# Layer 3 feed-forward: low-rank products in row groups over four banks, first bias within gelu, down side a step later; layer 2 feed-forward: transposed input used a step later

## The diff under test

In layer 3 ffn the leading tokens are held four times over (`lead`, 128 columns), and the selector too, so that `rank` gives its two 128x128 products on all 128 partitions in one bank with the 32-column ones. `up` is a plain copy by ScalarE in place of a masked spread over 512 columns by VectorE; each of the four low-rank products of `hidden` takes 32 rows and writes its own bank, behind all four products with `W1`. The bias moves into four gelu activations of 128 columns in place of one of 512. `down_rank` and `down` act two tiles behind `hidden` (one before) and `down_rank` comes first in the step. In layer 2 ffn every piece that uses the transposed tile acts one step later.

```diff
@@ layer2_ffn @@
-    nc, LAG = core.nc, 5
+    nc, LAG = core.nc, 6
...
     def tensor(pe, s):
-        if live(s, 5):
-            t, p = s - 5, 1 - q
+        if live(s, 6):
+            t, p = s - 6, q
...
-        if live(s, 3):
-            hidden(pe, s - 3, 1 - q)
+        if live(s, 4):
+            hidden(pe, s - 4, q)
         if live(s, 2):
             before.x_free(pe, s + NT + late)
             S.x_transpose(pe, s - 2, k["ident"])
...
@@ layer3_ffn @@
-    nc, LAG = core.nc, 4
+    nc, LAG = core.nc, 5
...
-    lead = S.two("lead", [P, 32])
+    lead = [S.sb(f"lead{n}", [P, P]) for n in range(3)]
+    t1, up, t2 = (S.two(n, [P, P]) for n in ("t1", "up", "t2"))
...
-    psX, psO, psA, psB, psH, psD = core.psX, core.psO, *core.bank[4:8]
+    psX, psO, psA, psD = core.psX, core.psO, core.bank[6], core.bank[7]
+    psH = [core.bank[2 + c][:, 0:P] for c in range(CH)]
...
     def rank(pe, t, p):
...
-        nc.tensor.matmul(psA[0:32, 0:P], lead[p][:, :], xT[p][:, :], start=True, stop=True)
-        nc.tensor.matmul(psA[0:32, P:2 * P], k["sel_token"][:, :], xh[p][:, :], start=True, stop=True)
+        nc.tensor.matmul(psA[:, 0:P], lead[t % 3][:, :], xT[p][:, :], start=True, stop=True)
+        nc.tensor.matmul(psA[:, P:2 * P], k["sel_token"][:, :], xh[p][:, :], start=True, stop=True)
         xs = xh[p][:, :].rearrange("p (r j) -> p j r", j=CH)
         for j in range(CH):
-            last = nc.tensor.matmul(psB[32 * j:32 * j + 32, 0:32], k["sel_token"][:, :], xs[:, j, :],
+            last = nc.tensor.matmul(psA[32 * j:32 * j + 32, 2 * P:2 * P + 32], k["sel_token"][:, 0:32], xs[:, j, :],
                                     start=True, stop=True)
...
     def hidden(pe, t, p):
-        pe.wait_ge(t1_done, t + 1)
-        pe.wait_ge(up_done, t + 1)
...
         for c in range(CH):
-            nc.tensor.matmul(psH[:, c * P:(c + 1) * P], k["l3_w1T"][:, c * P:(c + 1) * P], xT[p][:, :],
-                             start=True, stop=False)
-            last = nc.tensor.matmul(psH[:, c * P:(c + 1) * P], k["lora_up"][p][:, c * P:(c + 1) * P],
-                                    t1[p][:, :], start=False, stop=True)
+            nc.tensor.matmul(psH[c], k["l3_w1T"][:, c * P:(c + 1) * P], xT[p][:, :], start=True, stop=False)
+        pe.wait_ge(t1_done, t + 1)
+        pe.wait_ge(up_done, t + 1)
+        for c in range(CH):
+            r = slice(32 * c, 32 * c + 32)
+            last = nc.tensor.matmul(psH[c], up[p][r, :], t1[p][r, :], start=False, stop=True)
...
     def tensor(pe, s):
...
+        if live(s, 5):
+            down_rank(pe, s - 5, 1 - q)
         if live(s, 3):
             rank(pe, s - 3, 1 - q)
-        if live(s, 4):
-            down_rank(pe, s - 4, q)
-            down(pe, s - 4, q)
+        if live(s, 5):
+            down(pe, s - 5, 1 - q)
         if live(s, 2):
             before.x_free(pe, s + NT + late)
             S.x_transpose(pe, s - 2, k["ident"])
+        if live(s, 5):
+            down_last(pe, s - 5, 1 - q)
         if live(s, 3):
             hidden(pe, s - 3, 1 - q)
-        if live(s, 4):
-            down_last(pe, s - 4, q)

     def scalar(act, s):
...
+            nc.scalar.copy(up[p][:, :], psA[:, P:2 * P]).then_inc(up_done, 1)
...
-            nc.scalar.activation(Hd[p][:, :], psH[:, :], ACT.Gelu).then_inc(gelu_done, 1)
+            for c in range(CH):
+                last = nc.scalar.activation(Hd[p][:, c * P:(c + 1) * P], psH[c], ACT.Gelu,
+                                            bias=k["l3_b1"][:, c:c + 1])
+            last.then_inc(gelu_done, 1)

     def vector(dve, s):
...
-            nc.vector.tensor_tensor(t1[p][0:32, :], psA[0:32, 0:P], k["mask_up"][:, :], ALU.mult)\
-                .then_inc(t1_done, 1)
-            nc.vector.tensor_tensor(
-                k["lora_up"][p][0:32, :].rearrange("p (i c) -> p i c", i=CH),
-                psA[0:32, P:2 * P].unsqueeze(1).broadcast_to([32, CH, P]), k["sel_up"][:, :, :], ALU.mult)\
-                .then_inc(up_done, 1)
...
+            nc.vector.tensor_tensor(t1[p][:, :], psA[:, 0:P], k["mask_up"][:, :], ALU.mult).then_inc(t1_done, 1)
```

More of the change, by code:

```diff
@@ L211 @@
           "l3_w1T": [P, HID], "l3_w2T": [P, CH, P], "l3_scale": [P, 1],
-          "lora_up0": [P, HID], "lora_up1": [P, HID],
-          "mask_up": [32, P], "mask_down": [P, P], "sel_token": [P, 32], "sel_up": [32, CH, P],
+          "l3_b1": [P, CH], "mask_up": [P, P], "mask_down": [P, P], "sel_token": [P, P],
           "sel_down": [P, CH, 32]}
@@ L250, in weights @@
         k.update(views)
-    k["lora_up"] = k["lora_up0"], k["lora_up1"]
     k["tg"] = sb("tanh_gates", [P, 8])
@@ L424, in scale @@
         elif i == 8:
-            nc.gpsimd.tensor_scalar_mul(k["mask_up"], k["mask_up"], k["l3_scale"][0:32, :]).then_inc(done, 1)
+            nc.gpsimd.tensor_scalar_mul(k["mask_up"], k["mask_up"], k["l3_scale"]).then_inc(done, 1)
     SCALED = 8
@@ L1623, in small_head_attention @@
     layer = Layer(LAG, tensor, scalar, vector, gpsimd)
-    layer.freed = {4: (qk_read if rotary else q_ready, NT), 5: (sub_done, 2 * NT), 6: (sub_done, 2 * NT),
+    layer.freed = {2: (sub_done, 2 * NT), 3: (sub_done, 2 * NT), 4: (qk_read if rotary else q_ready, NT), 5: (sub_done, 2 * NT), 6: (sub_done, 2 * NT),
                    7: (pt_copied, 2 * NT)}
@@ L1692, in scalar @@
             act.wait_ge(core.filled, FILLED)
-        if live(s, 3):
-            t, p = s - 3, 1 - q
+        if live(s, 4):
+            t, p = s - 4, q
             act.wait_ge(r_done, t + 1)
@@ L1733, in vector @@
             S.bn_second(dve, s - 1)
-        if live(s, 4):
-            t, p = s - 4, q
+        if live(s, 5):
+            t, p = s - 5, 1 - q
             dve.wait_ge(kr_done, t + 1)
@@ L1741, in vector @@
             S.bn_third(dve, s - 1)
-        if live(s, 5):
-            dve.wait_ge(mixed_done, s - 4)
-            S.add_residual(dve, s - 5, mixed[1 - q][:, :], k["half_gate"][:, 6:7])
+        if live(s, 6):
+            dve.wait_ge(mixed_done, s - 5)
+            S.add_residual(dve, s - 6, mixed[q][:, :], k["half_gate"][:, 6:7])
     layer = Layer(LAG, tensor, scalar, vector, gpsimd)
@@ L1761, in layer3_ffn @@
     xT, xh = core.xT_ffn, core.xh
-    lead = S.two("lead", [P, 32])
-    t1 = S.two("t1", [P, P])
-    t2 = S.two("t2", [P, P])
-    down_rows = S.two("down_rows", [P, P])
+    lead = [S.sb(f"lead{n}", [P, P]) for n in range(3)]
+    t1, up, t2 = (S.two(n, [P, P]) for n in ("t1", "up", "t2"))
+    down_rows = [S.sb(f"down_rows{n}", [P, P]) for n in range(3)]
     Hd = core.hid[0]
-    psX, psO, psA, psB, psH, psD = core.psX, core.psO, *core.bank[4:8]
+    psX, psO, psA, psD = core.psX, core.psO, core.bank[6], core.bank[7]
+    psH = [core.bank[2 + c][:, 0:P] for c in range(CH)]
     ab_done, t1_done, up_done, rows_done, h_done, gelu_done, d_done, t2_done, copied = (S.sem(n) for n in (
         "ab_done", "t1_done", "up_done", "rows_done", "h_done", "gelu_done", "d_done", "t2_done", "copied"))
[L1771 to L1776, removed]
     def gpsimd(pool, s):
@@ L1785, in rank @@
         if t == 0:
-            before.free(pe, 4, 5)
+            before.free(pe, 6)
         if t >= 1:
@@ L1799, in hidden @@
     def hidden(pe, t, p):
-        pe.wait_ge(t1_done, t + 1)
-        pe.wait_ge(up_done, t + 1)
         if t == 0:
-            before.free(pe, 6)
+            before.free(pe, 2, 3, 4, 5)
         if t >= 1:
@@ L1819, in down_rank @@
         for j in range(CH):
-            last = nc.tensor.matmul(psD[32 * j:32 * j + 32, 0:P], lead[p][:, :], Hd[p][:, j * P:(j + 1) * P],
+            last = nc.tensor.matmul(psD[32 * j:32 * j + 32, 0:P], lead[t % 3][:, 0:32], Hd[p][:, j * P:(j + 1) * P],
                                     start=True, stop=True)
@@ L1828, in down @@
                              start=(c == 0), stop=False)
-        nc.tensor.matmul(psO[:, 0:P], k["ones_bf"][:, :], k["bias3"][:, P:2 * P],
-                         start=False, stop=False)
+        nc.tensor.matmul(psO[:, 0:P], k["ones_bf"][:, :], k["bias3"][:, P:2 * P], start=False, stop=False)
     def down_last(pe, t, p):
@@ L1834, in down_last @@
         pe.wait_ge(rows_done, t + 1)
-        nc.tensor.matmul(psO[:, 0:P], t2[p][:, :], down_rows[p][:, :], start=False, stop=True)\
+        nc.tensor.matmul(psO[:, 0:P], t2[p][:, :], down_rows[t % 3][:, :], start=False, stop=True)\
             .then_inc(core.o_done, 1)
@@ L1849, in tensor @@
             S.x_transpose(pe, s - 2, k["ident"])
+        if live(s, 5):
+            down_last(pe, s - 5, 1 - q)
         if live(s, 3):
             hidden(pe, s - 3, 1 - q)
-        if live(s, 4):
-            down_last(pe, s - 4, q)
     def scalar(act, s):
         q = s % 2
+        if live(s, 3):
+            t, p = s - 3, 1 - q
+            act.wait_ge(ab_done, t + 1)
+            if t >= 2:
+                act.wait_ge(h_done, t - 1)
+            act.wait_ge(rows_done, t + 1)
+            nc.scalar.copy(up[p][:, :], psA[:, P:2 * P]).then_inc(up_done, 1)
```

(35 more changed lines are left out.)

## The program it belongs to

```python
# layer 2 ffn (DIM 128); x is normalised before, the result is scaled by a gate and added
xr = mu_r * x + (1.0 - mu_r) * x_prev          # x_prev: x one token earlier
xk = mu_k * x + (1.0 - mu_k) * x_prev
r = sigmoid(xr @ W_r.T);  k = xk @ W_k.T
out = r * (square(relu(k)) @ W_v.T)

# layer 3 ffn (D 128, H 512)
lt = x[:, 1:17, :]                             # 16 leading tokens of each sequence
even, odd = lt[:, ::2, :], lt[:, 1::2, :]
m1 = (even[:, :4, :, None] * odd[:, :4, None, :]).reshape(Bx, Hx, Dx)
m2 = (even[:, 4:, :, None] * odd[:, 4:, None, :]).reshape(Bx, Dx, Hx)
h = x @ W1.T + scale * einsum('bsd,bhd->bsh', x, m1) + b1
h = gelu(h)
out = h @ W2.T + scale * einsum('bsh,boh->bso', h, m2) + b2
```

## Baseline

| what | value |
|---|---|
| time, median of 3 (range) | 1178.47 us (1177.41 to 1179.59) |
| profiled execution: time, span | 1178.73 us, 1176.9 us |
| busy share of the span: PE, PEld, DVE, ACT, POOL | 94%, 73%, 75%, 58%, 41% |
| chain that ended last, share of PE | 77% |
| granted clock, 1100 to 1150 us (layer 3 ffn) | 1.00 |
| busy in those 50 us: PE, DVE, ACT, POOL | 50.0, 27.7, 11.4, 6.6 us |
| one step of layer 3 ffn (start of L1791, 1101.17 to 1105.34) | 4.17 us |
| one step of layer 2 ffn (start of L1662's load, 860.17 to 861.79) | 1.62 us |

### Profiler output for the unedited kernel

One profiled execution on the slowest core, in us unless ns is written; L12 is line 12 of the kernel. 1 busy time (PEld: TensorE's weight loads), 2 busy tenths in 40 slices (PEclk: granted clock), 3 DMA queues, 4 the chain that ended last, 5 costly groups with the idle time before them and its releaser, 6 DMA issues.

```text
span 1176.9 us, 32370 instructions
## 1 busy us (share of the span) xinstructions
PE 1105.6 (94%) x11270; PEld 854.1 (73%) x11300; DVE 888.5 (75%) x2931; ACT 676.9 (58%) x1677; POOL 480.9 (41%) x584
## 2 busy tenths in 40 slices
PE   4888999999999999998899989999888999999998
PEld 3766766666666666665577768887777888889998
DVE  3777888888877787633688889997788999945554
ACT  2346777777777767765344468887454666622221
POOL 3665555555554444411344443332335454311110
PEclk9978999999999999999999999999998999989999
DMA  9100000000000000000000000000000000000000
GB/s 341 65 1 1 2 1 2 2 1 2 1 2 2 1 2 1 2 1 1 1 1 2 1 2 3 3 3 2 2 2 2 3 3 3 3 6 20 15 20 19
DMA packets 10465, 16.06 MB, mean 14 GB/s; under 512 B 578, under 2 KB 8771, under 8 KB 9923
## 3 DMA queue, kind: packets, MB, share of 16 engines
q1 hardware_dynamic: 10306, 14.00, 3.4%
HBM read 11.90 MB, written 2.10 MB: 12 GB/s over the span
## 4 chain that ended last, share of the span: by engine, by line
PE 77%; DVE 6%; issue 5%; POOL 5%; ACT 3%; DVEq 0%; ACTq 0%; POOLq 0%
PE banks L752 9%; PE banks L760 7%; PE banks L1449 5%; PE banks L1463 5%; PE banks L771 4%; PE banks L790 4%; PE banks L1436 4%; PE banks L1422 3%; PE banks L1827 3%; PE banks L1807 3%; PE banks L1809 2%; PE banks L1202 2%; POOL hidd L672 2%; PE banks L1177 2%; PE banks L781 2%
## 5 line engine op out<-in xcount | busy, mean ns | idle before, releaser
L170 POOL TENSOR_TENSOR rstd<-var,minus_half 128x1 f32<-128x1 f32 x192 | 107.1, 558 | 256.4 <-DVE var L163 256.4
L752 PE MATMUL banks<-context,AT 128*128 128x128 f32 x1024 | 140.8, 282 | 3.6 <-ACT B L402 2.2
L752 PEld LDWEIGHTS banks<-context,AT 128*128 128x128 f32 x1024 | 127.7, 194 | 9.6 <-issue 8.3
L760 PE MATMUL banks<-B,context 128*64 128x512 f32 x512 | 126.7, 610 | 3.5 <-ACT pack_l_att L813 2.2
L863 POOL TENSOR_TENSOR E<-E,a_rinv 128x512 f32<-128x512 f32 x64 | 66.6, 1062 | 113.6 <-DVE a_rinv L858 113.6
L1515 ACT COPY PT<-banks 128x512 f32<-128x512 f32 x128 | 74.6, 583 | 51.7 <-PE banks L1449 51.6
L834 DVE TENSOR_REDUCE a_rmax<-banks 128x8 f32<-128x512 f32 x64 | 44.2, 692 | 70.9 <-PE banks L771 70.9
L804 ACT COPY T<-banks 128x512 f32<-128x512 f32 x128 | 75.0, 587 | 39.1 <-PE banks L752 39.0
L192 DVE SCALAR_TENSOR_TENSOR residual<-banks,tanh_gates,residual 128x128 f32<-128x128 f32 x128 | 43.1, 337 | 71.6 <-PE banks L1835 54.8
L1386 POOL TENSOR_TENSOR Kd<-QK,pack_others 128x512 f32<-128x512 f32 x64 | 67.2, 1050 | 72.6 <-DVE rmax L1577 70.1
L672 POOL TENSOR_TENSOR hidd<-hidd,f_u 128x512 f32<-128x512 f32 x64 | 81.6, 1275 | 31.4 <-DVE f_u L663 28.8
(11 more groups left out here) (233 smaller groups left out, 3000.9 us busy)
## 6 DMA issues: line engine op xcount, KB each, us to landing
pack_others<-in_others SPq DMA_DIRECT2D x1, 3485.0 KB, 13.1
residual<-in_x SPq DMA_DIRECT2D x8, 256.0 KB, 6.3
context<-in_ctxT SPq DMA_DIRECT2D x8, 256.0 KB, 7.0
pack_l_att<-in_l_att SPq DMA_DIRECT2D x1, 2048.0 KB, 14.4
out_x<-residual SPq DMA_DIRECT2D x16, 128.0 KB, 1.8
pack_l_ffn<-in_l_ffn SPq DMA_DIRECT2D x1, 1664.0 KB, 9.4
pack_first<-in_first SPq DMA_DIRECT2D x1, 324.0 KB, 3.0
row_biases<-in_row_biases SPq DMA_DIRECT2D x1, 1.0 KB
```

The lines of the kernel that those rows point to most:

```text
L170: self.nc.gpsimd.tensor_tensor(n.rstd[t % 2][:, :], n.var[t % 2][:, :], minus_half[:, :], ALU.pow).then_inc(n.rstd_done, 1)
L752: last = self.nc.tensor.matmul(self.psM[j % 2][:, h * P:(h + 1) * P], self.k["AT"][:, 4 * j + h, :], self.core.ctx(t), start=True, stop=True)
L760: last = self.nc.tensor.matmul(self.psM[m % 2][64 * j:64 * j + 64, :], self.core.ctx(t)[:, 64 * b:64 * b + 64], self.k["B"][:, j, q4:q4 + ...
```

## A guess before measuring

TensorE's order of work was taken to bound both places. Layer 3's -4 us and layer 2's -5.5 us, less some 0.5 at its seam, summed to -9 us: 1169.5 us, range 1161 to 1177.

## On the chip

Change in run time: -0.69%.

The changed kernel takes 1170.93 us (median of 5 runs, 1168.03 to 1172.5) against 1178.47 us before (1177.41 to 1179.79): ratio 0.9931, 95% interval 0.9914 to 0.9949, so 0.7% faster. The forecast was 1169.5 us.

A forecast was written before the change was run, and what follows sets the result against it.

The forecast's parts named there:

- Layer 3, net: Layer 3 ffn: gain less what is given back, -0.12 us a step, times 32, -4 us.
- Four row-group products in 0.37 us, a gain of 0.52: Layer 3 ffn's hidden: four low-rank products overlap on different row groups, 0.37 us instead of 0.89.
- Rank and down_rank give back 0.40 us: Layer 3 ffn: fuller rank products hide no narrow ones, array use changes twice a step; +0.40 us on 0.90.
- ScalarE and VectorE stay below TensorE: Layer 3 ffn: VectorE (27.7 of 50 us busy) and ScalarE (11.4, about 1 us a step more) stay below TensorE.
- Seams of layer 3: End of layer 3 ffn: the extra drain step covers the last gelu's wait and costs about nothing.
- Layer 2: 0.20 us a step from a loop of 1.42 us: Layer 2 ffn: transposed-copy wait goes, relu's loop then limits the 1.62 us step; 0.2 us over about 28 steps, -5.5 us.
- Seam of layer 2 at 0.5 us: Seam of layer 2 ffn with the next attention: gives back some 0.5 us of layer 2's gain.
- The other side: Layer 3 ffn: row groups' weight loads follow one another, low-rank products stay 0.86 us, +13 us, 1186 us; chance of slower 0.11.

## Review

### Why the prediction was right, and in which step it missed

The kernel became 7.5 us faster (1178.47 to 1170.93 us), forecast was 9.0. The main cause is that the four low-rank products of layer 3's hidden stage now lie on four row groups of TensorE's array and overlap: their eight records (an fp32 product shows as two) take 0.44 us where eight full ones took 0.89, and with all four on one row group they took 1.09 us and the kernel 1191.18. TensorE has no idle time in layer 3 ffn, so what it saves there reaches the end. With layer 3's part alone the kernel took 1173.24 us, 5.2 less than before; with layer 2's part alone 1175.91, 2.6 less. Forecast were 4 us and 5, so the total came out near for a reason that is partly luck: layer 3 gave 1.2 us more and layer 2 some 2.4 less.

*Layer 3, net.* Forecast was 0.12 us a step, measured is 4.17 - 4.04 = 0.13. That is closer than its terms were, because their errors cancel:

- *Four row-group products in 0.37 us, a gain of 0.52.* They take 0.44, some 0.09 of it the change to the column groups of the products behind them, and the step from the full `W1` products into them costs a gap of 0.09 (eight records from 1104.81, 0.111 each, would end at 1105.70; the low-rank ones start at 1105.79). The hidden stage went from 1.78 to 1.42 us, a gain of 0.36.
- *Rank and down_rank give back 0.40 us.* They went from 0.90 to 1.23 us, 0.33, and a gap of 0.10 us ahead of them in the old order is gone, so 0.23 net. Two reasons were named: the two `rank` products now fill the array, and the array changes between full and split use twice a step and not once. The second is shown and is nearly all of it: with the narrow products moved next to the others on 32-column groups, and nothing else, the step fell by 0.31 us to 3.73 and the kernel to 1160.62 us. That step is 0.44 under the old one, which is what the low-rank products save, so the larger `rank` products cost next to nothing net. One round trip costs 0.09 us going in and about 0.2 coming out (0.11 ahead of the next full product, 0.10 more for its weight load, which is not hidden behind the product before).

The Trainium skill, "TensorEngine Tiling (Array Packing)", Key Properties, says that a change of tiling mode, not just of tile, drains the engine, and that different tiles load and multiply in parallel. The traces agree with both: 0.31 us a round trip, and 0.44 against 1.09 us for four row groups against one. The Trainium skill, "TensorE: Matmul & The Clock Gate", The mechanism (in Part 3), says in one place that a weight load overlaps products in flight only on another row group, and in another also when it goes to the background weight buffer. The run on one row group speaks against the first and fits the second: there the load of the third record starts at 1104.19 us, as the second product starts (1104.18), and the products follow each other at 0.11 us like full ones.

*ScalarE and VectorE stay below TensorE.* Right: 22.8 and 25.3 of 50 us. Four gelus of 128 columns with a bias take 1.15 us where one of 512 took 0.60, and TensorE waits for neither.

*Seams of layer 3.* Forecast as nothing. With layer 3's part alone 32 x 0.125 = 4.0 us of the 5.2 are steps; the rest is at fill and drain. The drain is in fact longer by the extra step, the term that was put at about nothing: from the start of the last `rank` to the end of the span it is 9.1 us before (1167.84 of 1176.9) and 10.0 in the changed kernel (1159.10 of 1169.1). The fill more than pays for it. The last two residuals of the attention before it lie 6.34 us apart before (1036.61, 1042.95) and 4.70 in the changed kernel (1034.30, 1039.00): the hidden stage of the first tile, which runs there at the lower clock, no longer waits 0.73 us for a low-rank factor, and it takes 2.59 us (1035.58 to 1038.17) instead of 3.54 (1038.81 to 1042.35).

*Layer 2: 0.20 us a step from a loop of 1.42 us.* **This is the step that failed.** The loop was the right one: the key product (the one whose result goes through the relu), transpose, two copies, relu, and the key product of the next tile, which waits for the relu to free its bank. With the key product in two banks by turns, which takes that wait away, the step fell to 1.42 us and the kernel took 1167.74 us; that this is again 1.42 is coincidence, as that step is free of the loop. In the changed kernel the loop takes 1.52 to 1.53 us, not 1.42. The 1.42 was read from a key product whose weight load had been hidden behind its forerunner, 0.22 us for the pair. Once that product is the one that waits, its load starts with the release and lies open: 0.33 us. The term is 0.10 us a step, 2.8 us in 28 steps, and not 5.5. That is more than the 1.5 us by which the total missed; layer 3, with 5.2 us against 4, made up for the rest.

*Seam of layer 2 at 0.5 us.* The trace has more on both sides. From the third-last output product of the attention before to the last is 7.21 us before and 8.93 in the changed kernel, with a granted clock of 0.73 from 820 to 830 us where it was 1.00; behind layer 2 ffn the dip is shorter (0.85 against 0.70 from 890 to 900 us). All five traces of kernels with the later step show a mean of 0.83 from 820 to 840 us, both without it show 1.00, which ties the dip to the step. Why it comes stays open: the clock of the changed kernel falls at about 821.3 us, and from 700 us up to there TensorE had been busy for 118.96 us with 2074 records in both kernels; with layer 2's part alone the dip comes only after 832 us. Measured with layer 2's part alone (2.6 us gained, 2.8 of it expected from the steps), the two seams cost about 0.2 us net, within the noise.

*The other side.* That weight loads of different row groups would follow one another was wrong: 0.44 us for eight, not 0.86.

### What to carry to other kernels

Where TensorE is the bound, count its changes between full and split use per step and put products split the same way together: here one round trip cost 0.31 us of a 4 us step, more than the 0.13 that the packing won net, and going from row groups to column groups seems to cost some 0.09 too. When a wait is taken from one product, find the loop that binds next and price the product at its end with its weight load open (0.33 us for a pair, not 0.22). Products of 32 rows gained here only where neighbours lay on different row groups: on one group they followed at 0.11 us a record, as full ones do, and the open first load and the change of use behind them made the eight dearer in all (1.09 us against 0.89).

### What the runs showed of the hardware

- Eight fp32 records of 32 rows by 128 columns, 128 columns moving: 0.44 us on four row groups, 1.09 us on one; eight full records take 0.89 us. Of the 1.09 us about 0.10 is the open first load and 0.09 the change to column groups at the end; the records between follow at 0.11 us.
- Going from full to split use left a gap of 0.09 us; coming back cost 0.11 us and left the next weight load open for another 0.10. From the last product on a row group to the first on a column group it was 0.20 us, between two stages on column groups 0.08.
- A product pair that starts at a semaphore's release takes 0.33 us to the next start, one in mid-stream 0.22.
- The granted clock at a seam moved with one pipeline step more: 1.00 to 0.83 on the mean of 820 to 840 us, at almost the same busy time of TensorE (15.87 and 15.94 of 20 us).
